# Top-k by counting on 8 cores: count products over all 128 columns and rows, other fillers, another order in first rounds

### Which function is being tuned?

```python
h = _layernorm(x) * (1 + cb) + sb
input_acts = gelu(einsum('bsd,nd->bsn', h, input_patterns))       # n = 2048
seq = input_acts.mean(axis=1)
top, idx = top_k(seq, 256)                                       # selection 0
input_repr = zeros.at[brow, idx].set(top)
process_acts = gelu(einsum('bn,pn->bp', input_repr, process_input_weights))
top_p, idx_p = top_k(process_acts, 128)                          # selection 1, of 1024
agg = einsum('bk,bkd->bd', softmax(top_p), process_values[idx_p])
out_acts = gelu(einsum('bd,od->bo', agg, output_input_weights))
top_o, idx_o = top_k(out_acts, 256)                              # selection 2, of 2048
out_per_seq = einsum('bk,bkm->bm', top_o, output_patterns[idx_o])
x = x + gb * out_per_seq[:, None, :]
```

### What does the change do?

The count products take 128 columns of `high` (17 of them written in each round, the others cleared once) and write 128 rows of counts; the product that hands out the found digit goes over 128 rows, of which 16 are written and the others cleared. For this `high` gets 136 elements per value and moves to another place in memory. Behind the counts stand one filler of 512 columns and one of 256 in place of two of 512. In the first rounds of selections 1 and 2 the key bits and nibbles of all values are made at once, `high` of the first part comes ahead of its `low_ge`, the parts are cut elsewhere (5 and 3 values in place of 3 and 5, 7 and 9 in place of 6 and 10), and the fillers ahead of the selection move in between. The gate product comes behind the transposes of `part`. Fillers are added behind the `fold` product and behind the transposes ahead of the third selection.

```diff
--- before.py
+++ after.py
@@ -68,10 +68,15 @@
 
 FIRST = P + 4 + 2 * TPB * HD
 LATER = 2 * KT + CH + 3 * P + 2
-FILL_COUNT = 2
+FILL_COUNT = 1
+FILL_HALF = 256
 FILL_FOUND = 2
 FILL_ROUND = 2
 FILL_SUMS = 4
+FILL_FIRST = (0, 2, 3)
+FILL_SECOND = 1
+FILL_GELU = 2
+FILL_FOLD = 1
 IDLE_FIRST = 14
 IDLE_SECOND = 12
 TAIL_CONSTS = 5
@@ -226,6 +231,7 @@
         place_over = placer(attn_slab, LATE_KIB)
         wp_over = place_over("wp_over", [P, JIN - WP_OWN, NPROC])
         weighted = place_over("weighted", [P, NPROC])
+        high = place_over("high", [P, JIN, P + 8], BF16)
 
         def wp_rows_of(j):
 
@@ -255,7 +261,6 @@
         resid = place("resid", [P, 2, JIN])
         found = place("found", [P, 2])
         nibble = place("nibble", [P, JIN], I32)
-        high = place("high", [P, JIN, LEVELS + 1], BF16)
         low_ge = place("low_ge", [P, 2, JIN, LEVELS], BF16)
         low_lt = place("low_lt", [P, 2, JIN, LEVELS], BF16)
         flags = place("flags", [P, LEVELS])
@@ -501,12 +506,17 @@
         def pieces(n, J):
 
 
-            return ((0, LATE), (LATE, J)) if n == 0 else ((0, 3 * J // 8), (3 * J // 8, J))
+            return ((0, LATE), (LATE, J)) if n == 0 else ((0, J // 4 + 3), (J // 4 + 3, J))
 
         def lows_of(r, i, piece):
 
 
             return (ROUNDS + 1) * r + (piece + 1 if i == 0 else i + 2)
+
+        def nibbles_of(r, i, piece):
+
+
+            return ROUNDS * r + i + (1 if r == 0 and i == 0 and piece == 0 else 2)
 
         def below_of(n):
 
@@ -1139,10 +1149,11 @@
                     turn(xh3[:, t % 2, :], KT, into=turned(step)).then_inc(x1T_ps, 1)
 
 
-            def keep_busy(times):
+            def keep_busy(times, into=ps_t, cols=FREE):
+
 
                 for _ in range(times):
-                    mm(ps_t[:, :], ones_b[:], filler[:])
+                    mm(into[:, 0:cols], ones_b[:], filler[:, 0:cols])
 
             def select(r):
                 J, N, K = SEL[r]
@@ -1153,13 +1164,15 @@
                     for piece, (first, end) in enumerate(pieces(n, J)):
                         if n == 0 and piece:
                             keep_busy(FILL_SUMS)
+                        if r and i == 0:
+                            keep_busy(FILL_SECOND if piece else FILL_FIRST[r])
                         pe.wait_ge(high_ready, 2 * n + piece + 1)
                         pe.wait_ge(low_ge_ready, lows_of(r, i, piece))
                         for j in range(first, end):
-                            mm(count_bank(n)[0:LEVELS, 0:LEVELS], high[:, j, 0:LEVELS], low_ge[:, i % 2, j, :], j == 0, False)
+                            mm(count_bank(n)[:, 0:LEVELS], high[:, j, 0:P], low_ge[:, i % 2, j, :], j == 0, False)
                         pe.wait_ge(low_lt_ready, lows_of(r, i, piece))
                         for j in range(first, end):
-                            last = mm(count_bank(n)[0:LEVELS, 0:LEVELS], high[:, j, 1:LEVELS + 1], low_lt[:, i % 2, j, :],
+                            last = mm(count_bank(n)[:, 0:LEVELS], high[:, j, 1:P + 1], low_lt[:, i % 2, j, :],
                                       False, j == J - 1)
                     last.then_inc(counts_ps, 1)
                     if r == 1 and i == 0:
@@ -1169,9 +1182,10 @@
                         pe.wait_ge(gb_ready, 1)
                         pe.transpose(ps_v[:, 0:P], pmax[:].broadcast_to((P, P)), ident).then_inc(pmaxT_ps, 1)
                     keep_busy(FILL_COUNT)
+                    keep_busy(1, cols=FILL_HALF)
                     pe.wait_ge(found_ready, n + 1)
-                    mm(below_of(n), ones_b[0:LEVELS, :],
-                       found[0:LEVELS, i % 2:i % 2 + 1].bitcast(BF16)[:, 1:2]).then_inc(below_ps, 1)
+                    mm(below_of(n), ones_b[:],
+                       found[:, i % 2:i % 2 + 1].bitcast(BF16)[:, 1:2]).then_inc(below_ps, 1)
                     keep_busy(FILL_FOUND)
 
 
@@ -1186,7 +1200,7 @@
                 mm(rank, ones_b[:], above_sum[:].broadcast_to((P, J)), False, True).then_inc(rank_ps, 1)
                 keep_busy(FILL_ROUND)
 
-            pe.wait_ge(tail_set, 16 * TAIL_CONSTS + 5)
+            pe.wait_ge(tail_set, 16 * TAIL_CONSTS + 7)
             select(0)
 
 
@@ -1207,13 +1221,12 @@
             last.then_inc(proc_ps, 1)
 
 
-            mm(ps_v[:, E:2 * E], spread[96:96 + B, :], gate_rows[96:96 + B, :]).then_inc(gates_ps, 1)
             pe.wait_ge(part_ready, 1)
             for k in range(2):
                 last = pe.transpose(ps_t[:, k * P:(k + 1) * P], part[:, k * P:(k + 1) * P], ident)
             last.then_inc(pa_ps, 1)
+            mm(ps_v[:, E:2 * E], spread[96:96 + B, :], gate_rows[96:96 + B, :]).then_inc(gates_ps, 1)
             pe.wait_ge(vals_ready, 1)
-            keep_busy(FILL_ROUND)
             select(1)
 
 
@@ -1229,6 +1242,7 @@
 
             pe.wait_ge(agg_rows_ready, 1)
             mm(ps_v[:, 0:B], agg_rows[:], fold[:]).then_inc(agg_ps, 1)
+            keep_busy(FILL_FOLD)
 
 
             pe.wait_ge(agg_ready, 1)
@@ -1244,8 +1258,8 @@
                 for k in range(2 * h, 2 * h + 2):
                     last = pe.transpose(ps_t[:, k * P:(k + 1) * P], oa_rows[:, k * P:(k + 1) * P], ident)
             last.then_inc(oaT_ps, 1)
+            keep_busy(FILL_GELU, ps_v)
             pe.wait_ge(vals_ready, 2)
-            keep_busy(FILL_ROUND)
             select(2)
 
             pe.wait_ge(masked_ready, 3)
@@ -1560,6 +1574,8 @@
             dve.memset(ones_b[:], 1.0).then_inc(tail_set, 1)
             dve.memset(filler[:], 1.0).then_inc(tail_set, 1)
             dve.memset(ones_f[:], 1.0).then_inc(tail_set, 1)
+            dve.memset(found[:], 0.0).then_inc(tail_set, 1)
+            dve.memset(high[:], 0.0).then_inc(tail_set, 1)
             dve.tensor_copy(upper_b[:], upper_f[:]).then_inc(tail_set, 1)
             dve.tensor_scalar(out_b[:], ident, -4.0 * NIN, None, ALU.mult).then_inc(tail_set, 1)
             for bank_part in (ps_s[0][:, :], ps_s[1][:, :], ps_qk[:, :], ps_o[:, 0:E]):
@@ -1595,11 +1611,12 @@
             def low_nibbles(r, i, js, piece):
 
 
-                times = lows_of(r, i, piece)
                 shape = (P, js.stop - js.start, LEVELS)
-                dve.tensor_scalar(nibble[:, js], key_all[:, js], 24 - 8 * i, LEVELS - 1, ALU.logical_shift_right,
-                                  ALU.bitwise_and).then_inc(nibble_ready, 1)
-                dve.wait_ge(nibble_ready, times)
+                if piece == 0 or r == 0:
+                    turned_now = slice(0, SEL[r][0]) if r else js
+                    dve.tensor_scalar(nibble[:, turned_now], key_all[:, turned_now], 24 - 8 * i, LEVELS - 1,
+                                      ALU.logical_shift_right, ALU.bitwise_and).then_inc(nibble_ready, 1)
+                dve.wait_ge(nibble_ready, nibbles_of(r, i, piece))
                 nib = nibble[:, js].unsqueeze(2).broadcast_to(shape)
                 dve.scalar_tensor_tensor(out=low_ge[:, i % 2, js, :], in0=nib, scalar=0.0,
                                          in1=nibbles[:].unsqueeze(1).broadcast_to(shape), op0=ALU.subtract,
@@ -1609,6 +1626,14 @@
                                              in1=nibbles[:].unsqueeze(1).broadcast_to(shape), op0=ALU.subtract,
                                              op1=ALU.is_lt).then_inc(low_lt_ready, 1)
 
+            def highs(n, js, rest, below):
+
+
+                shape = (P, js.stop - js.start, LEVELS + 1)
+                dve.scalar_tensor_tensor(out=high[:, js, 0:LEVELS + 1], in0=rest[:, js].unsqueeze(2).broadcast_to(shape),
+                                         scalar=below, in1=levels[:, n % ROUNDS:n % ROUNDS + 1, :].broadcast_to(shape),
+                                         op0=ALU.subtract, op1=ALU.is_ge).then_inc(high_ready, 1)
+
             def input_sums(piece):
 
                 js = slice(*pieces(0, JIN)[piece])
@@ -1629,17 +1654,20 @@
                     below = below_of(n - 1) if i else 0.0
                     if i:
                         dve.wait_ge(below_ps, n)
+                    if r and i == 0:
+                        all_bits(vals, slice(0, J), r + 2)
                     for piece, (first, end) in enumerate(pieces(n, J)):
                         js = slice(first, end)
-                        if i == 0:
-                            if n == 0:
-                                input_sums(piece)
-                            all_bits(vals, js, 2 * r + piece + 1)
+                        if n == 0:
+                            input_sums(piece)
+                            all_bits(vals, js, piece + 1)
                             low_nibbles(r, 0, js, piece)
-                        shape = (P, end - first, LEVELS + 1)
-                        dve.scalar_tensor_tensor(out=high[:, js, :], in0=rest[:, js].unsqueeze(2).broadcast_to(shape),
-                                                 scalar=below, in1=levels[:, i:i + 1, :].broadcast_to(shape),
```

(8 more changed lines are left out.)

### Where does the old version spend its time?

The page is one execution under the profiler, slowest core; times in us unless marked ns, Lnnn a source line. Parts: engine busy times, 40 slices in busy tenths (PEclk is TensorE's granted clock), DMA queues, the critical chain, the costliest instruction groups (busy, mean ns, idle before and its releaser), DMA issues.

```text
span 180.1 us, 4551 instructions; the slowest of 8 cores (176.1 to 180.1 us)
## 1 busy us (share of the span) xinstructions
PE 164.9 (92%) x1716; PEld 118.1 (66%) x1724; DVE 107.9 (60%) x367; ACT 90.2 (50%) x253; POOL 42.1 (23%) x76
## 2 busy tenths in 40 slices
PE   6389699999999999999999999999989979968991
PEld 2135379889898988978888888888555433424450
DVE  3157997989999898864434246000675855546432
ACT  3047657777797979694546565455320033322000
POOL 4131402727282654715051410000000000000000
PEclk9978999999999999999999999999999997998598
DMA  4898973030303213040000000001999129950003
GB/s 78 243 289 299 265 254 116 5 116 4 116 5 116 75 49 120 2 120 0 0 0 0 4 2 0 0 0 35 284 303 384 53 51 269 332 170 4 0 4 116
DMA packets 10998, 19.29 MB, mean 107 GB/s; under 512 B 1456, under 2 KB 8032, under 8 KB 10592
## 3 DMA queue, kind: packets, MB, share of 16 engines
q1 hardware_dynamic: 10624, 18.74, 33.1%
q10 hardware_dynamic: 352, 0.25, 0.6%
HBM read 18.47 MB, written 0.52 MB: 105 GB/s over the span
## 4 chain that ended last, share of the span: by engine, by line
PE 88%; DVE 6%; issue 3%; ACT 1%; DVEq 0%
PE ps_f L840 33%; PE ps_o L840 10%; PE ps_s L840 10%; PE ps_v L840 9%; PE ps_t L840 9%; PE ps_qk L840 8%; PE ps_t L927 4%; PE ps_f L927 2%; PE ps_v L1089 1%; DVE low_ge L1604 1%; PE ps_qk L927 1%; DVE nibble L1600 1%; PE ps_t L1245 0%; DVE high L1640 0%; DVE qk_rot L1380 0%
## 5 line engine op out<-in xcount | busy, mean ns | idle before, releaser
L676 ACT ACTIVATE ps_f<-ps_f 128x512 f32<-128x512 f32 x31 | 18.1, 583 | 20.8 <-PE ps_f L840 20.8
L840 PE MATMUL ps_f<-h_hi,pat_hi 128*128 128x512 f32 x62 | 24.6, 398 | 0.0
L840 PE MATMUL ps_f<-h_hi,pat_lo 128*128 128x512 f32 x62 | 24.3, 391 | 0.0
L840 PE MATMUL ps_f<-h_lo,pat_hi 128*128 128x512 f32 x62 | 24.2, 390 | 0.0
L840 PE MATMUL ps_t<-filler,ones_b 128*128 128x512 bf16 x54 | 19.7, 441 | 2.2 <-issue 0.8
L580 POOL TENSOR_TENSOR rstd<-var_eps,nhalf 128x1 f32<-128x1 f32 x16 | 8.8, 549 | 27.1 <-DVE var_eps L1277 27.1
L840 PEld LDWEIGHTS ps_f<-h_hi,pat_lo 128*128 128x128 f32 x62 | 11.6, 188 | 2.5
L840 PEld LDWEIGHTS ps_f<-h_hi,pat_hi 128*128 128x128 f32 x62 | 11.7, 188 | 2.4
L840 PEld LDWEIGHTS ps_f<-h_lo,pat_hi 128*128 128x128 f32 x62 | 11.7, 188 | 2.2
L802 ACT ACTIVATE low_lt<-low_ge 128x256 bf16<-128x256 bf16 (+5 forms) x13 | 4.5, 349 | 14.3 <-DVE low_ge L1604 14.3
L1338 DVE TENSOR_TENSOR blocks<-ps_s,later_sb 128x512 f32<-128x512 f32 x16 | 10.2, 681 | 0.6 <-PE ps_s L840 0.6
(11 more groups left out here) (254 smaller groups left out, 397.7 us busy)
## 6 DMA issues: line engine op xcount, KB each, us to landing
wp_own<-wp_t SPq DMA_DIRECT2D x7, 512.0 KB, 3.5
wp_over<-wp_t SPq DMA_DIRECT2D x1, 2560.0 KB, 12.7
pat_raw<-pat_t SPq DMA_DIRECT2D x1, 2048.0 KB, 10.3
wp_over<-wp_t SPq DMA_DIRECT2D x1, 2048.0 KB, 18.7
outpat_sb<-outpat SPq DMA_DIRECT2D x1, 2048.0 KB, 15.5
wmod_sb<-wmod SPq DMA_DIRECT2D x1, 1024.0 KB, 10.5
wout_sb<-wout_t SPq DMA_DIRECT2D x1, 1024.0 KB, 10.0
wmod_sb<-wmod SPq DMA_DIRECT2D x1, 512.0 KB, 8.0
```

The lines of the kernel that those rows point to most:

```text
L676: act.activation(group_bank(n)[:, :], group_bank(n)[:, :], ACT.Gelu, accum_out=acc[:, b, j, half:half + 1]).then_inc(gelu_done, 1)
L840: return pe.matmul(out_ap, lhsT, rhs, start=start, stop=stop, skip_group_check=True)
```

### What were the times without the change?

| what | value |
|---|---|
| time, median of 3 runs | 181.98 us (181.22 to 183.03) |
| profiled execution, its own time | 181.99 us |
| its span, slowest core (core 2) | 180.1 us |
| spans of cores 0 to 7 | 178.6, 179.4, 180.1, 176.1, 178.9, 178.3, 178.9, 176.3 us |
| mean granted TensorE clock of cores 0 to 7 | 0.97, 0.957, 0.958, 0.989, 0.966, 0.966, 0.967, 0.983 |
| busy share on core 2 | PE 92%, DVE 60%, ACT 50%, POOL 23% |

### Faster or slower?

Faster: a run takes 2.9% less time than it did.

The kernel after took 0.9712 of the time before, 95% interval 0.9644 to 0.978. Its four runs gave 177.28, 177.51, 183.10 and 183.36 us (median 180.31); in the last two one core was some 6 us behind the others with a lower mean TensorE clock, which happens to both kernels, so the ratio rests on the first two, 177.4 us. Before took 182.5 us on the same chip. The forecast was 179.2 us, 176.2 to 182.0 us.

A forecast was written before the change was run, and what follows sets the result against it. The tail was taken as bound by a chain hopping between TensorE and VectorE, twelve rounds in sequence, with TensorE's clock falling in some. Savings of 1.9 us plus 0.9 us for the clock gave 179.2 us, between 176.2 and 182.0 us.

The forecast's parts named there:

- The widened products cost nothing: Count products in the tail: fifteen 128-column loads take 0.45 us, with as few moving columns as a count's, so no cost.
- clearing the larger tile: Clearing of the larger high tile: falls where VectorE waits for the activations, off the path.
- The shorter filler is worth 1.2 us: Behind the counts: half a filler fewer saves about 0.1 us of a 0.25 us wait, over 12 rounds 1.2 us.
- The new order is worth 0.6 us: First rounds of later selections: one key and one nibble operation leave VectorE's chain, 0.3 us for each of two selections.
- The later gate product is worth 0.1 us at most: Gate product placed behind the transposes: saves 0.1 us at most.
- The clock is worth 0.9 us, and the shorter fillers may cost it: TensorE's clock: wider products may hold it up, counted 0.9 us, a quarter of 4 us; but the fillers shrink.
- The strongest other way was a clock that falls on more rounds, 184 us: Every core: shorter fillers let the clock fall on more rounds, costing about 4 us against 1.9 us saved; slower-by-over-1% chance 0.09.

### Why the time fell, and where the forecast was right and where wrong

**The main cause.** Two parts of the change carry it, each worth about 1.3% alone. The wide products, put alone into the kernel before, gave a ratio of 0.9866 (0.9823 to 0.9909): they shorten the tail, from the end of the last activation's accumulation to the last addition to the output rows, by 1.29 us on a core whose TensorE clock stays full. The new order of VectorE's first rounds, alone, gave 0.9867 (0.9818 to 0.9916): it shortens the tail by 0.70 us at full clock and took away most of the time in which TensorE was granted half its clock in the tail, 9.3 us in place of 51.4 us, summed over the eight cores of one profiled execution each. The whole change gave 0.9712 (0.9644 to 0.978). With one of them undone in the changed kernel the ratio was 0.9882 (0.9851 to 0.9914; width undone, 179.3 us) and 0.9864 (0.9812 to 0.9916; order undone, 178.5 us). The rest of the change brought nothing measurable beside them: without the moved and added fillers the ratio was 0.9801 (0.9741 to 0.986; 177.3 us), with long fillers behind the counts 0.9785 (0.9745 to 0.9825; 177.4 us), and both intervals overlap that of the whole change.

**The sum at full clock.** The tail of a core at full clock fell from 44.99 to 42.86 us. Steps through kernels that were run: the wide products take it to 43.70 us (1.29 us less); order, later gate product and the added fillers to 43.07 us (0.63 us less); the shorter filler to 42.86 us (0.21 us less). That is 2.13 us, where the forecast had 1.9 us, but with other terms in it: the largest was put at nothing and the one put highest was nearly gone, so that the two sums are near each other is luck. The time fell by 5.1 us where the forecast had 2.8 us; by the slowest tails, which fell by 4.40 us, 2.27 us are clock regained less new waits, where 0.9 us had been counted.

- *The widened products cost nothing.* Right that they cost nothing: ten loads of 128 columns from an odd element took 0.33 us where ten of 16 columns had taken 0.31 us, and clearing the larger tile took 0.96 us on VectorE, which then stood idle for 14 us ahead of the tail. Wrong in that they were given no term: this was the largest, 1.29 us, 0.17 us a round (2.11 to 1.94 us). It lies in one step: from the found digit to the load that hands it out it was 0.25 us before and is 0.06 us with wide products alone. Between wide counts and a filler the next weights begin to load while those of the counts still load; between narrow counts and a filler they load behind the counts' loads, 0.10 us later in all (0.03 us behind their end in place of 0.07 us ahead of it), and the load that hands out the digit comes 0.09 us later as well. The trace shows these starts; that the change of width between two products makes the wait is the reading of it, and counts and hand-out product were not widened apart. The Trainium skill's page "TensorE: Matmul & The Clock Gate" (section "Architectural detail: the array is 16× 32×32, not 1× 128×128") says that TensorE's queue can pull a weight load ahead of a running product; both kinds of round agree with it, as the filler's load starts 0.17 us ahead of the end of the counts' products in a wide round (132.17 against 132.34 us) and 0.07 us ahead in a narrow one (132.67 against 132.74 us): they differ in how early it comes.
- *The shorter filler is worth 1.2 us.* This step failed. Put alone into the kernel before, it did what was worked out in a round, 0.10 us, but 0.81 us in the full-clock tail: 12 rounds were counted, and at full clock only seven of them had the wait of 0.25 us between digit and load, while the other five had 0.05 to 0.12 us. And the wait that it shortens, to 0.15 us, is the same that the wide products shorten to 0.06 us, so beside them 0.21 us was left. Alone it brought nothing in the time, 1.0102 (1.0016 to 1.0189, of two runs, the longer of them held up ahead of the tail), and TensorE's clock was at half for 78.5 us over the eight cores in place of 51.4 us.
- *The new order is worth 0.6 us.* Right at full clock: 0.70 us alone, 0.69 us when undone; alone it took 0.4 us from the stretch up to the first digit of selection 1 and 0.4 us from that of selection 2. Missed: alone it takes most of the half clock away too.
- *The later gate product is worth 0.1 us at most.* Right: 0.96 us to 0.91 us from the start of `part` to the start of `pa`.
- *The clock is worth 0.9 us, and the shorter fillers may cost it.* Too small, and laid to the wrong part. The slowest tail stood 3.28 us above the full-clock tail before; after, nothing of its 1.01 us is clock. The granted clock in the tail was 0.50, which is 1.2 of 2.4 GHz, for 51.4 us summed over eight cores before, for 9.3 us with the new order alone, 37.5 us with the wide products alone and 6.9 us with all, in one profiled execution each. By the same page of the Trainium skill (section "What's actually happening") the slow level of the clock is the default and the engine's activity lifts it; the 78.5 us when fillers alone were cut agree with that. A moved or added filler was not needed for it (10.2 us without them), nor the width (13.6 us), nor, with all else changed, the new order (10.1 us).
- *The strongest other way was a clock that falls on more rounds, 184 us.* It was a real one for the clock: with the shorter filler alone more rounds fell to half clock, and the kernel took 182.56 us, no less than the 181.5 us before on that chip. Beside the new order and the wide products it did not come.

**How far one profile can be trusted on the clock.** A single profile scatters: wide products with the later gate product gave 15.7 us, but they fell also in selection 2, where that product cannot act. Each run's granted clocks tell more. The table has the half clock of the whole run, over eight cores, ahead of the tail and behind it too, for the runs that the ratios rest on; kernels of one row ran on one chip:

| kernel before on this chip | changed kernels |
|---|---|
| 37 to 65 us | wide products alone 46 to 61; shorter filler alone 93 and 109; all but width 21 to 34; all but shorter filler 21 to 39 |
| 45 to 77 us | all but the moved and added fillers 22 to 47; all but the new order 7 to 39 |
| 55 to 111 us | wide products and later gate product 30 to 57; new order alone 29 to 62, median 36 |
| (not compared) | the whole change 26 and 27 |

So the width alone does not hold the clock. The new order mostly does so alone, but the rest of the change does so without it too. What that rest has beside the wide products is the later gate product, the shorter filler, which alone lost clock, and the moved and added fillers; it may be that these fillers and the gate product stand in for the order, and they were not run apart. Which wait in the first rounds had been the decisive one stays open.

**What was given back.** The first selection ends sooner after the tail's start, and the stages behind it meet the last weights in flight: on one core after, PE waited 0.4 us for the large weights and 0.5 us for the next ones, and its two stretches up to `part` and up to the output values' activation were 0.62 and 0.37 us longer than on a core without these waits, which is its 1.01 us above the full-clock tail but for 0.02 us.

### What carries over to other kernels?

Two savings of one wait do not add: before summing, ask of each term whether another part of the change already removes what it shortens (0.81 us alone became 0.21 us). In a chain of small products between fillers, try neighbouring products of one width, even if most columns are empty, and look for when the next weights start against the end of the loads before. A filler is priced twice, by what it blocks and by what it holds up: cut it only after the waits around it are shorter. Look at every core, since one core at half clock can make the time of all eight, and at the clock of every run, since that of one profile scatters by 10 us and more.

### What was not expected of the hardware?

- Narrow counts and a narrow hand-out product (16 columns of counts, 16 rows of digit) between fillers of 128 columns cost 0.17 us a round against wide ones, although the loads have nearly the same pitch (the time of ten less that of one, over nine): (0.33 - 0.10) / 9 is 0.026 us wide, (0.31 - 0.09) / 9 is 0.024 us narrow.
- With 0.81 us of filler time taken out of the chain of the kernel before, up to 20.5 us of one core's tail were at half clock, against at most 10.2 us before, and that tail was 50.10 us where one at full clock was 44.18 us.
- PE's busy share did not tell the levels of the clock apart: 3.67 us of 4 on a stretch at 0.50 of the clock and 3.71 us on one at 1.00.
